# Stores of x move to ScalarE's queue, five chunks of layer 0 go first, and SyncE's loads are put in another order

## The chip, the cores and the metric

The kernel runs on the 8 cores of one Trainium2 chip, the same program on each, with 64 of the 512 samples per core and no traffic between cores. The metric is the device time in microseconds of the slowest core, as a median over runs. Engines are called PE (matmul), DVE (elementwise), ACT (activation functions), POOL and SP; a "queue" is an engine's stream of instructions, in which it also issues its DMAs and waits for semaphores. SP does nothing but wait and issue DMAs.

## The reference

```python
e = stack([tbl_f[ids[:, f]] for f in range(39)])       # x: (512, 39, 32)
hidden, finals = x, []
for i in range(3):                                     # W0 (39*39, 200), W1 and W2 (39*100, 200)
    z = einsum('bmd,bnd->bmnd', x, hidden).reshape(B, -1, 32)
    cur = relu(einsum('bcd,co->bod', z, W[i]) + b[i])  # 200 outputs
    if i < 2: hidden, direct = cur[:, :100], cur[:, 100:]
    else: direct = cur
    finals.append(direct)
z = concat(finals, axis=1).sum(-1)                     # (512, 400)
h = relu(concat([z, dense_ctx], 1) @ W_top1 + b_top1)
h = relu(h @ W_top2 + b_top2);  y = h @ W_top3
```

So each of three layers multiplies x with the layer's input, field by field, and mixes the products with a big matrix. Nearly all time goes into the products (DVE) and their mixing (PE).

## The kernel before

**Work and order.** A core's 64 samples are cut into 8 chunks of 8 samples (256 columns). A pass is one layer of one chunk. `PASSES` (line 71) fixes the order: first `LEAD` passes of layer 0 (chunks 0 to 3), then layer 1 and layer 0 in turn (layer 1 of chunk 0, layer 0 of chunk 4, layer 1 of chunk 1, ...), then the 8 passes of layer 2. A pass is cut into units of at most 7 tiles: a layer-0 pass is one unit (two for chunks 0 and 1), a pass of layer 1 or 2 is five units (7, 6, 7, 6 and 5 tiles). Units are numbered k = 0, 1, 2, ... over all passes; chunk 0 has units 0 and 1, chunk 1 has 2 and 3, chunk 2 has 4, chunk 3 has 5. All engines walk through the units in this order.

**One unit.** DVE makes the products z (`make_products`, L576), ACT rounds them to a high part (`make_hi`, L443), DVE subtracts to get the low part (`make_lo`, L590), and PE multiplies both parts with the weights (`mix_unit`, L658). DVE issues `make_products(k + 1)` before `make_lo(k)`. There are three buffers for z. Behind a pass's last unit come ACT's `copy_mix` (L450), DVE's `add_main` (L596), PE's `turn` (L676, a transposition), and three units later ACT's `activate` (L454) and `store_hidden` (L476), which writes the layer's output to DRAM for the next layer. PE has three places for results. Before the first unit of pass p it waits until pass p - 3 has been read, which for a layer-0 pass is the semaphore that `activate(p - 3)` raises.

**Weights.** The pieces of W1 (`FIRST_PIECE[1]` + 0 to 4; 7, 6, 7, 6 and 5 tiles of 200 columns, 126 or 128 rows, float32) are loaded raw and split into a high part by ACT (`split_hi`, L436) and a low part by DVE (`split_lo`, L543). `SPLIT_BEHIND` names the unit behind which each piece is split on both engines: pieces 0 to 4 behind units 4 to 8. On ACT the split stands right behind `make_hi(k)` and ahead of `activate`.

**How x gets in.** POOL gathers the rows of x by indirect DMA, three gathers per chunk (L421), into `gathered`. SP waits for a chunk's gathers and stores them to DRAM, `x_rows` (`store_x`, L286; for chunks 1 to 7 two DMAs, of 3 x 104 and 2 x 104 rows of 128 bytes). From there SP loads them back in the layout that the products need: `load_pairs(c)` for layer 0 (`x_own` L312 with 117 KB and `pairs` L320 with 819 KB), `load_fields` (L340) for layers 1 and 2, beside `load_hidden` (L330) for the layer's input. `wait_stored(0)` is the wait of SP until `store_hidden` of pass 0 has landed. SP works through all of it in one written order:

```python
load_mirror(sp, W0_PIECES - 1); store_x(0); load_pairs(0); store_x(1); store_x(2)
load_pairs(1); store_x(3); load_pairs(2); store_x(4); load_raw(sp, FIRST_PIECE[1])
load_pairs(3); store_x(5); load_fields(0, 0, 0, UNIT, 0); store_x(6)
load_raw(sp, FIRST_PIECE[1] + 1); store_x(7); wait_stored(0); load_hidden(0, 0, 0) ...
```

The mirror loaded here is the second half of W0's mirrored part. DVE adds it to W0 (`fold`) before it makes the first product.

Of the kernel before, what the change touches and what calls it, by code (L numbers as in the profile page):

```python
# [24 lines left out]
BATCH, FIELDS, DIM = 512, 39, 32  # L25
# [7 lines left out]
CHUNKS = OWN // CHUNK_BATCH  # L33
# [23 lines left out]
GATHERS = 3  # L57
GATHER_FIELDS = FIELDS // GATHERS
GATHER = GATHER_FIELDS * CHUNK_BATCH
# [7 lines left out]
TILES_OF = [PARTNER_TILES, sum(GRID_TILES), sum(GRID_TILES)]  # L67


LEAD = 4  # L70
PASSES = [(0, c) for c in range(LEAD)]
for chunk in range(CHUNKS):
    PASSES.append((1, chunk))
# [62 lines left out]
assert PASSES[0] == (0, 0) and PASS_OF[1, 0] not in HALVED and PASS_OF[2, 0] not in HALVED  # L136


SPLIT_BEHIND = {4 + n: FIRST_PIECE[1] + n for n in range(LAYER_PIECES)}
W2_PASSES = [PASS_OF[1, CHUNKS - 3], PASS_OF[1, CHUNKS - 2], PASS_OF[1, CHUNKS - 1]]  # L140
SPLIT_BEHIND |= {FIRST_UNIT[W2_PASSES[n // 2]] + 2 + 2 * (n % 2): FIRST_PIECE[2] + n for n in range(LAYER_PIECES)}


W2_BEHIND = {W2_PASSES[0]: (0, 1), W2_PASSES[1]: (2, 3), W2_PASSES[2]: (4,)}


PARTS = {0: 0, 1: 1, LAYER_PIECES - 1: 2}
# [3 lines left out]
def tower(nc, table, context_t, ids, identity, w0, w0_mirror, w1, w2, biases,  # L151
          w_top1, b_top1, w_top2, b_top2, w_top3, out):

    with ExitStack() as whole:
# [103 lines left out]
        def load_raw(engine, n):  # L258
            layer, first, count = PIECES[n]
            source = (w0, w1, w2)[layer][rows_of(layer, first), first:first + count]  # L260
            engine.dma_start(piece_raw(n), source).then_inc(raw_loaded[n], 16)

        def load_mirror(engine, n):
            _, first, count = PIECES[n]
            engine.dma_start(mirror[0:PAIR_ROWS, first:first + count], w0_mirror[:, first:first + count]
                             ).then_inc(mirror_loaded[n], 16)

        def turned(p):
            return mix[p % BANK_SLOTS][0:HIDDEN, :, 0:CHUNK]

# [7 lines left out]

        @block.sync
        def _(sp):  # L280
            def store_x(c):


                def store(first, count, row):
                    rows = x_rows[c, row:row + count * GATHER_FIELDS, :].rearrange("f (b d) -> (f b) d", d=DIM)
                    sp.dma_start(rows.rearrange("(q r) d -> r q d", r=GATHER),  # L286
                                 gathered[0:GATHER, c, first:first + count]).then_inc(x_stored[c], 16)

                if c > 0:
                    sp.wait_ge(gathered_chunk[c], 16 * GATHERS)  # L290
                    store(0, GATHERS, 0)
                    store(0, REPEATED_GATHERS, FIELDS)
                    return
                for q in range(GATHERS):
                    sp.wait_ge(gathered_first[q], 16)
                    if q < REPEATED_GATHERS:

                        first = x_rows[c, q * GATHER_FIELDS, :]
                        rows = bass.AP(tensor=first.tensor, offset=first.offset,
                                       ap=[[DIM, GATHER], [FIELDS * CHUNK, 2], [1, DIM]])  # L300
                        sp.dma_start(rows, gathered[0:GATHER, c, q:q + 1].to_broadcast([GATHER, 2, DIM])
                                     ).then_inc(x_stored[c], 16)
                    else:
                        store(q, 1, q * GATHER_FIELDS)

            def load_pairs(c):
                slot, p = c % PAIR_SLOTS, PASS_OF[0, c]
# [51 lines left out]
                load_fields(g, 1, 0, FIELD_TILES[1], 2)  # L359

            sp.dma_start(all_ids[0:GATHER], ids).then_inc(ids_loaded, 16)
            load_mirror(sp, W0_PIECES - 1)
            store_x(0)
            load_pairs(0)
            store_x(1)
            store_x(2)
            load_pairs(1)
            store_x(3)
            load_pairs(2)
            store_x(4)  # L370
            load_raw(sp, FIRST_PIECE[1])
            load_pairs(3)
            store_x(5)
            load_fields(0, 0, 0, UNIT, 0)
            store_x(6)
            load_raw(sp, FIRST_PIECE[1] + 1)
            store_x(7)
            wait_stored(0)
            load_hidden(0, 0, 0)
            load_fields(0, 0, UNIT, FIELD_TILES[0] - UNIT, 1)  # L380
            load_raw(sp, FIRST_PIECE[1] + 2)
            load_raw(sp, FIRST_PIECE[1] + 3)
            load_hidden(0, 1, 2)
            load_fields(0, 1, 0, FIELD_TILES[1], 2)
            load_raw(sp, FIRST_PIECE[1] + 4)
            sp.dma_start(mixed[HIDDEN:TOP1_ROWS], context_t).then_inc(context_loaded, 16)

            for p in range(PASS_OF[1, 0] + 1, len(PASSES)):
# [41 lines left out]
        def _(act):  # L430
            def split_hi(n):
                if n < W0_PIECES:
                    act.wait_ge(w0_folded, n + 1)
                else:
                    act.wait_ge(raw_loaded[n], 16)
                act.activation(piece_half(n, HI), piece_raw(n), ACT.Copy).then_inc(w_hi_made[n], 1)  # L436
# [54 lines left out]
                    last.then_inc(results_read[p % BANK_SLOTS], 1)  # L491


            for n in range(W0_PIECES):
                load_raw(act, n)
                if n < W0_PIECES - 1:
                    load_mirror(act, n)
            for tile, source in [(ident[:], identity), (bias[0:HIDDEN], biases), (top1_bias[:], b_top1)]:
                act.dma_start(tile, source).then_inc(small_loaded, 16)
            for n in range(W0_PIECES):  # L500
                split_hi(n)
            for k in range(len(UNITS)):
                make_hi(k)
                if k in SPLIT_BEHIND:
                    split_hi(SPLIT_BEHIND[k])
                for distance in range(TURNED_AFTER, TURNED_AFTER + 2 * CHUNK_BATCH // SUMS_AT_ONCE):
# [274 lines left out]
```

## Time and profile before

| | |
|---|---|
| median of 3 runs (lowest to highest) | 408.67 us (408.32 to 408.8) |
| the profiled execution, its own time | 408.8 us |
| its span, slowest core (core 6) | 406.0 us |
| spans of the 8 cores | 397.0 to 406.0 us |
| PE matmul busy | 357.9 us (88%) |
| DVE busy | 342.4 us (84%) |
| ACT busy | 217.7 us (54%) |
| POOL busy | 26.8 us (7%) |
| moved by DMA | 63.25 MB, 156 GB/s over the span |

The busy times are of core 6. All times of the trace are counted from the start of a core's span. The 2.8 us between the span and the execution's own time lie outside the program's instructions. The granted clock is TensorE's, as a share of its full 2.4 GHz.

### The profile page before, as it was taken

To read this page: it belongs to the slowest core of one execution; us is meant where nothing else is said; L and a number is where in the kernel's file an instruction comes from. 1 tells how busy PE (TensorE), PEld (TensorE's weight loads), DVE (VectorE), ACT (ScalarE), POOL (GpSimd) and SP (SyncE) were. 2 spreads that over 40 slices of the span, in tenths; PEclk is the share of its full clock that TensorE was granted. 3 is DMA by queue.
4 is the path that set the end of the run, shared out by engine and by line. 5 is a ranking of instruction groups with operands and counts; after the bars stand their busy time and mean duration, and the time that the engine had idled before them with its cause. 6 is when DMAs were issued, how large, how long until landed. Compare 5 with 4: busy or idle time off the path is not lost.

```text
span 406.0 us, 5986 instructions; the slowest of 8 cores (397.0 to 406.0 us)
## 1 busy us (share of the span) xinstructions
PE 357.9 (88%) x2406; PEld 352.0 (87%) x2406; DVE 342.4 (84%) x233; ACT 217.7 (54%) x510; POOL 26.8 (7%) x29
## 2 busy tenths in 40 slices
PE   0057666999999999999998999999999999999992
PEld 0056556999999999999998999999999999999980
DVE  0245659999999999999999999999999999999610
ACT  1012626538474654838484746576576757666620
POOL 4776000000000000000000000000000000000000
PEclk9996885999999999999999999999999999999996
DMA  4459779798986519487847272998536281800000
GB/s 141 110 130 255 194 176 240 231 233 200 240 225 192 151 56 243 142 218 193 224 107 227 53 239 68 246 213 200 172 101 199 72 237 42 259 2 0 2 0 0
DMA packets 23939, 63.25 MB, mean 156 GB/s; under 512 B 7143, under 2 KB 12811, under 8 KB 23809
## 3 DMA queue, kind: packets, MB, share of 16 engines
q1 hardware_dynamic: 20597, 59.83, 55.1%
q10 hardware_dynamic: 2548, 2.74, 2.2%
q0 software_dynamic: 768, 0.32, 0.8%
q8 instruction: 18, 0.29, 0.3%
q14 instruction: 8, 0.07, 0.1%
HBM read 60.70 MB, written 2.17 MB: 155 GB/s over the span
## 4 chain that ended last, share of the span: by engine, by line
PE 70%; DVE 12%; issue 7%; DMA 6%; SPq 2%; ACT 1%; DVEq 0%; ACTq 0%
PE mix L658 67%; DVE z L576 5%; DVE z_lo L590 4%; DMA w_raw<-w 3%; PE mix L676 2%; DMA hidden_rows<-activated 2%; DVE w_split L543 1%; DMA pairs<-x_rows 1%; PE mix L706 1%; DMA x_rows<-gathered 1%; SPq L286 0%; SPq L312 0%; SPq L320 0%; ACT activated L454 0%; ACT w_split L436 0%
## 5 line engine op out<-in xcount | busy, mean ns | idle before, releaser
L658 PE MATMUL mix<-w_split,z_hi 126*128 126x400 f32 (+4 forms) x1166 | 227.8, 346 | 26.0 <-issue 22.7
L658 PEld LDWEIGHTS mix<-w_split,z_hi 126*128 126x128 f32 (+2 forms) x1166 | 204.2, 193 | 26.6 <-issue 22.7
L443 ACT ACTIVATE z_hi<-z 126x1792 fp32r<-126x1792 f32 (+5 forms) x91 | 136.9, 1506 | 108.9 <-DVE z L576 92.9
L590 DVE TENSOR_TENSOR z_lo<-z,z_hi 126x1792 fp32r<-126x1792 f32 (+5 forms) x91 | 160.9, 1769 | 0.2 <-issue 0.2
L576 DVE TENSOR_TENSOR z<-fields,hidden 126x1792 f32<-126x1792 f32 (+3 forms) x81 | 144.7, 1786 | 13.2 <-PE mix L658 6.9
L658 PEld LDWEIGHTS mix<-w_split,z_lo 126*128 126x128 f32 (+2 forms) x1104 | 139.7, 196 | 16.0 <-DVE z_lo L590 12.2
L658 PE MATMUL mix<-w_split,z_lo 126*128 126x200 f32 (+2 forms) x1104 | 141.4, 279 | 13.0 <-DVE z_lo L590 9.7
L488 ACT ACTIVATE mix<-mix,bias 100x32 f32<-100x32 f32 x176 | 45.2, 260 | 0.2 <-PE mix L676 0.2
L450 ACT ACTIVATE copied<-mix 128x400 f32<-128x400 f32 x24 | 12.1, 504 | 49.4 <-PE mix L658 32.3
L488 ACT ACTIVATION_READ_ACCUMULATOR mix<-mix,bias 100x1 f32 x176 | 36.8, 209 | 0.0
L576 DVE TENSOR_TENSOR z<-pairs,x_own 117x1792 f32<-117x1792 f32 (+2 forms) x10 | 16.4, 1648 | 16.3 <-DMA pairs<-x_rows 15.4
L421 POOL DMA_INDIRECT gathered<-table,table_rows x24 | 26.4, 1099 | 7.3 <-issue 7.0
L436 ACT ACTIVATE w_split<-w_raw 126x1400 fp32r<-126x1400 f32 (+4 forms) x12 | 13.8, 1154 | 12.4 <-DMA w_raw<-w 6.4
L543 DVE TENSOR_TENSOR w_split<-w_raw,w_split 126x1400 fp32r<-126x1400 f32 (+4 forms) x12 | 16.2, 1350 | 1.7 <-ACT w_split L436 1.7
L596 DVE TENSOR_TENSOR copied<-mix,copied 128x400 f32<-128x400 f32 x23 | 13.1, 569 | 5.0 <-issue 4.1
L676 PE MATMUL mix<-ident,copied 128*100 128x128 f32 x96 | 15.4, 285 | 1.2 <-issue 1.0
L676 PEld LDWEIGHTS mix<-ident,copied 128*100 128x100 f32 x96 | 10.6, 133 | 1.5 <-issue 1.1
L454 ACT ACTIVATE activated<-mix,bias 100x256 f32<-100x256 f32 (+1 forms) x26 | 11.0, 463 | 0.9 <-PE mix L676 0.9
L538 DVE TENSOR_TENSOR w_raw<-w_raw,mirror 117x800 f32<-117x800 f32 (+1 forms) x2 | 1.8, 884 | 8.4 <-DMA mirror<-w_mirror 8.4
L618 DVE TENSOR_SCALAR activated<-mix,bias 100x128 f32<-100x128 f32 x2 | 0.6, 344 | 6.5 <-PE mix L676 6.5
L630 DVE TENSOR_TENSOR t<-mix,top_bias 64x256 f32<-64x256 f32 x1 | 0.4, 416 | 5.6 <-PE mix L706 5.6
L706 PE MATMUL mix<-top,t 128*64 128x256 f32 x8 | 3.4, 603 | 0.0
(17 smaller groups left out, 17.5 us busy)
## 6 DMA issues: line engine op xcount, KB each, us to landing
fields<-x_rows SPq DMA_DIRECT2D x16, 882.0 KB
fields<-x_rows SPq DMA_DIRECT2D x16, 756.0 KB
fields<-x_rows SPq DMA_DIRECT2D x16, 640.0 KB, 11.6
pairs<-x_rows SPq DMA_DIRECT2D x6, 819.0 KB
hidden<-hidden_rows SPq DMA_DIRECT2D x16, 252.0 KB
w_raw<-w SPq DMA_DIRECT2D x4, 689.1 KB
w_raw<-w SPq DMA_DIRECT2D x4, 590.6 KB
hidden<-hidden_rows SPq DMA_DIRECT2D x16, 128.0 KB, 9.3
```

What stands on the lines that cost most here:

```text
L421: pool.indirect_dma_start(out=gathered[0:GATHER, c, q, :], out_offset=None, in_=table, in_offset=bass.IndirectOffsetOnAxis(ap=table_rows[0 ...
L436: act.activation(piece_half(n, HI), piece_raw(n), ACT.Copy).then_inc(w_hi_made[n], 1)
L443: act.activation(z_hi[k % Z_SLOTS][area(k)], z[k % Z_SLOTS][area(k)], ACT.Copy).then_inc(hi_made, 1)
L450: act.activation(copied[:], mix[p % BANK_SLOTS][:, :, 0:MIX], ACT.Copy).then_inc(passes_copied, 1)
L454: return act.activation(out, turned(p)[:, blocks, P * half:P * (half + 1)], ACT.Relu, bias=bias[0:HIDDEN, PASSES[p][0], half:half + 1])
L488: last = act.activation(place, place, ACT.Relu, bias=bias[0:HIDDEN, layer, half:half + 1], accum_out=mixed[0:HIDDEN, part, CHUNK_BATCH * c ...
L543: dve.tensor_tensor(piece_half(n, LO), piece_raw(n), piece_half(n, HI).bitcast(F32), ALU.subtract).then_inc(w_lo_made[n], 1)
L576: dve.tensor_tensor(z[k % Z_SLOTS][rows, tiles], many, one.unsqueeze(1).to_broadcast([rows.stop, tiles.stop, CHUNK]), ALU.mult).then_inc(p ...
L590: dve.tensor_tensor(z_lo[k % Z_SLOTS][area(k)], z[k % Z_SLOTS][area(k)], z_hi[k % Z_SLOTS][area(k)].bitcast(F32), ALU.subtract).then_inc(l ...
L596: dve.tensor_tensor(copied[:], mix[p % BANK_SLOTS][:, :, MIX:2 * MIX], copied[:], ALU.add).then_inc(totals_made, 1)
L658: mm = pe.matmul(place[:, b, 0:len(halves) * MIX], part[k % Z_SLOTS][rows, i, P * b:P * (b + 1)], w[layer][rows, halves[0]:halves[-1] + 1, ...
L676: last = pe.transpose(turned(p)[:, b, P * half:P * (half + 1)], copied[:, b, HIDDEN * half:HIDDEN * (half + 1)], ident[:])
```

## The change

`LEAD` becomes 5, so that layer 0 of chunk 4 comes before layer 1 of chunk 0. Unit 6 is now layer 0 of chunk 4, and layer 1 of chunk 0 has units 7 to 11. W1's pieces 0 to 4 are split behind units 5 to 9. The stores of x for chunks 1 to 7 leave SP's queue for ACT's: chunk 1 behind `split_hi(1)`, chunk c from 2 to 7 behind `make_hi(c - 1)`. SP keeps the store of chunk 0. SP's second mirror load comes behind that store, its loads of pairs come one after another with W1's piece 0 behind those of chunk 1, and W1's piece 1 comes behind `wait_stored(0)` and the loads of chunk 0's hidden rows and fields. ACT issues its three small loads behind `split_hi(0)`.

```diff
-LEAD = 4
+LEAD = 5
-SPLIT_BEHIND = {4 + n: FIRST_PIECE[1] + n for n in range(LAYER_PIECES)}
+SPLIT_BEHIND = {5 + n: FIRST_PIECE[1] + n for n in range(LAYER_PIECES)}
+STORED_BEHIND = {c - 1: c for c in range(2, CHUNKS)}
...
+        def store(engine, c, first, count, row):
+            rows = x_rows[c, row:row + count * GATHER_FIELDS, :].rearrange("f (b d) -> (f b) d", d=DIM)
+            engine.dma_start(rows.rearrange("(q r) d -> r q d", r=GATHER),
+                             gathered[0:GATHER, c, first:first + count]).then_inc(x_stored[c], 16)
...
             sp.dma_start(all_ids[0:GATHER], ids).then_inc(ids_loaded, 16)
+            store_first_x()
             load_mirror(sp, W0_PIECES - 1)
-            store_x(0)
             load_pairs(0)
-            store_x(1)
-            store_x(2)
             load_pairs(1)
-            store_x(3)
+            load_raw(sp, FIRST_PIECE[1])
             load_pairs(2)
-            store_x(4)
-            load_raw(sp, FIRST_PIECE[1])
             load_pairs(3)
-            store_x(5)
+            load_pairs(4)
             load_fields(0, 0, 0, UNIT, 0)
-            store_x(6)
-            load_raw(sp, FIRST_PIECE[1] + 1)
-            store_x(7)
             wait_stored(0)
             load_hidden(0, 0, 0)
             load_fields(0, 0, UNIT, FIELD_TILES[0] - UNIT, 1)
-            load_raw(sp, FIRST_PIECE[1] + 2)
-            load_raw(sp, FIRST_PIECE[1] + 3)
+            for n in range(1, LAYER_PIECES - 1):
+                load_raw(sp, FIRST_PIECE[1] + n)
             load_hidden(0, 1, 2)
             load_fields(0, 1, 0, FIELD_TILES[1], 2)
-            load_raw(sp, FIRST_PIECE[1] + 4)
+            load_raw(sp, FIRST_PIECE[1] + LAYER_PIECES - 1)
...
+            def store_x(c):
+                act.wait_ge(gathered_chunk[c], 16 * GATHERS)
+                store(act, c, 0, GATHERS, 0)
+                store(act, c, 0, REPEATED_GATHERS, FIELDS)
...
+            split_hi(0)
             for tile, source in [(ident[:], identity), (bias[0:HIDDEN], biases), (top1_bias[:], b_top1)]:
                 act.dma_start(tile, source).then_inc(small_loaded, 16)
-            for n in range(W0_PIECES):
-                split_hi(n)
+            split_hi(1)
+            store_x(1)
             for k in range(len(UNITS)):
                 make_hi(k)
+                if k in STORED_BEHIND:
+                    store_x(STORED_BEHIND[k])
                 if k in SPLIT_BEHIND:
                     split_hi(SPLIT_BEHIND[k])
```

## Rows read from the trace of the kernel before

**Rows 1.** The cores' spans and mean granted clocks, the fastest and the slowest.

```profile
core 4: 397.0 us, clock 0.977
core 6: 406.0 us, clock 0.962
```

**Rows 2.** Core 6, chain that ended last: start, duration, what.

```profile
10.49 2.35 DMA x_rows<-gathered
...
43.77 6.30 DMA hidden_rows<-activated
...
51.78 11.75 DMA w_raw<-w
...
65.70 6.78 PE mix L658 x28
```

**Rows 3.** Core 6, stretches: length, busy PE PEld DVE ACT POOL, clock, DMA share, GB/s.

```profile
22.70:25.50 2.80, 2.80 (x9) 2.77 (x10) 1.10 (x1) 0.58 (x1) 2.19 (x3) 1.00 0.30 34
30.00:36.00 6.00, 4.51 (x17) 4.49 (x17) 3.44 (x4) 1.06 (x1) 4.71 (x4) 0.51 0.92 266
36.00:42.00 6.00, 4.01 (x24) 3.42 (x24) 3.38 (x3) 3.18 (x4) 1.96 (x2) 0.93 0.88 230
42.00:46.00 4.00, 2.62 (x14) 2.28 (x13) 1.94 (x1) 2.24 (x4) 0.00 (x0) 1.00 0.91 223
65.70:72.70 7.00, 7.00 (x33) 6.95 (x33) 6.62 (x6) 6.09 (x7) 0.00 (x0) 0.62 0.88 258
72.70:176.90 104.20, 104.20 (x721) 104.19 (x719) 102.62 (x70) 57.90 (x114) 0.00 (x0) 1.00 0.71 188
176.90:221.80 44.90, 43.48 (x291) 42.24 (x289) 44.87 (x29) 27.98 (x53) 0.00 (x0) 1.00 0.70 195
```

**Rows 4.** Core 6, SP's DMA issues: start, time from first to last issue, what.

```profile
15.54 7.38 SPq L286 DMA_DIRECT2D x_rows<-gathered  x4
22.97 0.82 SPq L312 DMA_DIRECT2D x_own<-x_rows  x1
...
42.25 0.78 SPq L286 DMA_DIRECT2D x_rows<-gathered  x2
43.07 0.42 SPq L261 DMA_DIRECT2D w_raw<-w  x1
...
74.86 0.80 SPq L330 DMA_DIRECT2D hidden<-hidden_rows  x1
```

**Rows 5.** Core 6, ACT in order of time; brackets hold idle time before, and releaser.

```profile
49.87 1.20 ACT L436 ACTIVATE w_split<-w_raw 126x1200 fp32r<-126x1200 f32 x1 [2.05 <-DMA w_raw<-w]
...
63.56 1.37 ACT L436 ACTIVATE w_split<-w_raw 126x1400 fp32r<-126x1400 f32 x1 [4.38 <-DMA w_raw<-w]
64.83 0.82 ACT L454 ACTIVATE activated<-mix,bias 100x256 f32<-100x256 f32 x2
...
65.73 0.29 ACTq L476 DMA_DIRECT2D hidden_rows<-activated  x1
```

**Rows 6.** Core 6, DVE in order of time.

```profile
57.36 2.02 DVE L590 TENSOR_TENSOR z_lo<-z,z_hi 117x1792 fp32r<-117x1792 f32 x1
59.30 0.57 DVE L596 TENSOR_TENSOR copied<-mix,copied 128x400 f32<-128x400 f32 x1
...
60.11 1.40 DVE L543 TENSOR_TENSOR w_split<-w_raw,w_split 126x1200 fp32r<-126x1200 f32 x1
...
81.79 2.01 DVE L576 TENSOR_TENSOR z<-pairs,x_own 117x1792 f32<-117x1792 f32 x1
```

**Rows 7.** Core 6, waits from 66 to 390 us: total, times, longest.

```profile
PE mix L658 <- DVE z_lo L590: 1.4, 3, 1.0
```

**Rows 8.** DMA issues of the whole span by size, each in KB of 1,024 bytes.

```profile
fields<-x_rows SPq DMA_DIRECT2D x16, 882.0 KB
...
pairs<-x_rows SPq DMA_DIRECT2D x6, 819.0 KB
...
w_raw<-w SPq DMA_DIRECT2D x4, 590.6 KB
```

More of the change, by code:

```diff
@@ L280, in _, with store_first_x @@
         def _(sp):
[L281 to L293, printed above, removed]
+            def store_first_x():
+                c = 0
                 for q in range(GATHERS):
@@ L303, in store_x @@
                     else:
-                        store(q, 1, q * GATHER_FIELDS)
+                        store(sp, c, q, 1, q * GATHER_FIELDS)
             def load_pairs(c):
```

## The prediction

> **What bounds the kernel now.** I read the cores' spans first. They differ by 9 us between cores that run the same program on as much data [rows 1], so something before the steady part must differ; I work on core 6, which sets the time. The chain that ended last shows what: until 65.70 us it jumps between DMAs, stores and short operations, and from 65.70 on it is almost only PE [rows 2]. The stretches confirm it. From 65.70 to 176.90 PE is busy throughout, and from 176.90 to 221.80 it lacks 1.42 us [rows 3]; in the whole time from 66 to 390 us it waits 1.4 us for DVE [rows 7]. So every microsecond by which the unbroken part starts earlier comes off the end, as far as DVE can follow. DVE nearly can't: it is busy 102.62 of 104.20 us and 44.87 of 44.90 us in those stretches [rows 3].
>
> What holds the start back is a queue. PE begins unit 6 at 65.70 (28 matmuls at a granted clock of 0.62 over the first 7.00 us [rows 3]). It needs a place for results, which `activate(1)` frees. That stands on ACT behind the split of W1's piece 2, which waits for a load until 63.56; then come 1.37 us of split and 0.82 us of activation [rows 5]. The load was issued at 51.78 and took 11.75 us [rows 2], because SP stood before that until the first hidden rows were stored, 6.30 us from 43.77 [rows 2]. Earlier SP stood too: between its stores of chunks 1 and 2 it waited for gathers, so the pairs of chunk 1 were issued only at 22.97 [rows 4], and the DMA engines moved 34 GB/s around that time [rows 3].
>
> **The change part by part.** The amount of work on PE, DVE and ACT stays the same. What changes is which unit stands where in the head, and when data comes.
>
> *The new gate.* Unit 6 is now layer 0 of chunk 4 and still needs `activate(1)`, but at k = 6 that now stands behind the split of W1's piece 1, not 2. So the question is when piece 1 lands.
>
> *When the pairs of chunk 1 are issued.* ACT can store chunk 1 about when SP does now, 15.54 [rows 4], since `split_hi(1)` ahead of it waits only for the second mirror. That load is issued behind the store of chunk 0, about 11 us, with 274 KB, while the DMA engines have little else to do; DVE has nothing to do then until the pairs of chunk 0 arrive, so I cost its delay at nothing. Without this cover it would cost up to the some 10 us by which the load is later. A store on idle engines lands in 2.35 us [rows 2], which lets SP issue the pairs of chunk 1 at 15.54 + 1.0 (two issues) + 2.35 = 18.9. The other bound is today's 22.97. The pairs of chunk 0 are in flight at the same time and will slow the store, so I take the middle, 20.5, rounded down.
>
> *What must flow from then until piece 1 has landed.* SP's new order puts ahead of it four times pairs with `x_own`, (819 + 117) x 4 = 3,744 KB; piece 0, 126 x 1,400 x 4 bytes = 689 KB; the first fields, 882 KB; hidden rows, 252 KB; the other fields, 756 KB; piece 1 itself, 591 KB (three of these sizes stand in [rows 8], the others follow from their shapes). Together 6,914 KB = 7.08 MB. Stores of x (six of 65 KB), gathers (six of 39 KB) and one hidden store (100 KB) add 0.74 MB, which makes 7.82 MB. While the queues were full, from 30 to 46 us, the engines moved (266 x 6 + 230 x 6 + 223 x 4) / 16 = 242 GB/s [rows 3], so this takes 32.3 us. From an issue until data flows I take 2.5 us, about the slack stretch after 22.97 [rows 3, 4]. Piece 1 lands at 20.5 + 2.5 + 32.3 = 55.3. The same rule applied to before gives 22.97 + 2.5 + 5.66 MB / 242 GB/s = 48.9 for piece 1 there, and the split began at 49.87 [rows 5]; so it is about 1 us kind.
>
> *PE's side.* 55.3 + 1.20 for the split [rows 5] + 0.82 = 57.3, against 65.70: 8.4 us earlier. What PE has left from unit 6 on is the same sum of matmuls in both kernels (one pass of layer 0 is exchanged with the place of layer 1's first), and I assume the same low clock at the start. For this the next gate must hold as well: pass 5 needs `activate(2)` behind piece 2, which flows 689 KB / 242 GB/s = 2.9 us after piece 1; unit 6 alone covers that.
>
> *DVE's side.* In its queue `add_main(3)` stands ahead of `split_lo` of piece 1 and waits for ACT's copy (0.5 us behind the activation): 57.3 + 0.5 + 0.57 + 1.40 [rows 6] = 59.8. Before, that split ended at 61.5 [rows 6], so this is only 1.7 us earlier. But by then DVE has done more: the products and low parts of chunk 4's layer-0 unit (2.01 + 2.02) and one `add_main` (0.57) [rows 6], 4.6 us. That is 6.3 us ahead. It has idle time to close as well, 0.38 + 1.58 + 0.03 = 2.0 us up to 221.80 [rows 3], but a new wait of some 1.2 us for unit 6's end before `add_main(4)`. DVE's side thus gives 6.3 to 7.1 us; as the smaller of the two sides it decides. I take 6.8, as most of the idle time should go once PE isn't behind.
>
> *ACT's queue.* It gets 14 DMA issues of some 0.4 us each and seven waits for gathers. Behind each wait stand the split, `activate`, `copy_mix` and the next `make_hi`, for which DVE and PE wait. Chunk 2's gathers were in before 22.9 [rows 4], about when ACT comes to its store behind `make_hi(1)`; chunks 3 to 5 leave more room. Chunk 6's gathers were in by 42.25 at the latest [rows 4], and ACT reaches that store at about 40, behind `make_hi(5)`; a stall of 2 us there, with chunk 7's behind it, ends long before 55.3, so it costs nothing unless piece 1 comes much earlier. SP loses the issues of 14 stores, some 6 us of its queue, which was mostly waiting anyway.
>
> *Stores beside SP's loads.* Today a store stands in the same DMA queue as the loads. On ACT's queue it shares the engines with them. The nearest row is the hidden store issued at 65.73, when the engines moved 258 GB/s: SP could issue the load that waits for it only at 74.86 [rows 3 to 5], 9.1 us for 100 rows, where an idle store of x took 2.35 [rows 2]. A store of x has 520 short rows. Bounds for each: 2.4 us and about 9 us, or the time until SP's earlier loads have drained. The Trainium skill ("DMA: Bandwidth & Descriptors", Queues, rings and completion order) says that each DMA engine goes round its queues one packet of several descriptors at a time; by that a store of short rows needs only a few turns and the low end would hold, as in the second case below. The trace of before has no store of x on that queue to show it.
>
> **Sum.** The profiled execution took 408.8 us (span 406.0 + 2.8), 0.1 above the median. 408.8 - 6.8 = 402.0 us.
>
> **The rivals.** *(a) Fast stores, 0.22.* Pairs of chunk 1 go at 18.9 and the engines hold 266 GB/s: piece 1 at 18.9 + 2.5 + 29.4 = 50.8, 4.5 us earlier than forecast, and DVE's side gives 10.8 to 11.3: about 398. For it speaks how idle the engines are around 22 us; against it that 223 to 230 GB/s are as frequent as 266.
>
> *(b) One late store, 0.14.* Store 4 stands behind `make_hi(3)`, and that behind `copy_mix(0)`, which waits for unit 1 on PE. It is issued at some 31 us, under the pairs of chunks 2 and 3. If it lands only when these have drained, 2.35 + 2.5 = 4.9 us pass in which no load flows before the pairs of chunk 4. Piece 1 lands at 60.2, the gain falls to 1.9 us: 406.9.
>
> *(c) The transfers are the bound anyway, 0.06.* Pairs of chunk 1 at 22.97 as now, at 223 GB/s: 22.97 + 2.5 + 35.1 = 60.6, and DVE's side leaves 1.5 us: about 407.5, at the edge of what can be told from no change. In the Trainium skill (same page, Issuing engines are not separate DMA queues) moving DMAs to another issuer saves only issue time. Against this case stand 34 GB/s [rows 3]: SP's order, not the engines, was in the way.
>
> *(d) Slower, 0.08.* The store of every one of chunks 2, 3 and 4 waits for a drained queue, since SP keeps loads in flight ahead of each: 3 x 4.9 = 14.6 us without flow. Piece 1 would land at 69.9, and the kernel takes 402.0 + 14.6 = 416.6. It decides from 6.8 us of such gaps on, more than one late store. Against it: ACT issues stores 2 and 3 one or two units before SP needs them.
>
> **How the numbers follow.** The forecast has 0.50, with a range of its own of 399.5 to 404.5 (piece 1 between 53 and 58). The whole range takes in most of (a) and part of (b): 396.5 to 406.5, leaving (d), (c) and the far half of (b). Differences within 0.2% (0.8 us) can't be told from no change. Faster: 0.50 + 0.22 + 0.14 + half of (c) = 0.89; the same: 0.04; slower: 0.07.
>
> **What would show it.** On the slowest core: pairs of chunk 1 issued near 20.5 and no earlier than 18; the ACT split of 126x1200 near 55.3; PE's unit 6 (now 117 rows) at 57 and no stretch of PE waits over 2 us from there to 390; DVE without idle time from 60 to about 215. GB/s of 230 to 260 from 23 to 55 without a hole; a hole of 2 us or more ahead of a load of pairs is (b) or (d). The prediction is wrong in mechanism if PE's gate is another than `activate(1)`, if DVE isn't the tighter side, or if ACT's wait for gathers of chunk 6 or 7 holds PE.

## The result, and the profile after

The changed kernel takes 417.5 us (median of 4 runs) against 408.7 us before. The ratio is 1.0172, with a 95% interval of 1.0126 to 1.0219: it is slower, where 402.0 us was forecast. All ratios leave out executions in a second, slower state, here one of 460 us, in which the cores of one die had a clock of 0.80 to 0.82. The profiled execution took 417.67 us, its slowest core, 4, has a span of 414.7 us. PE and DVE are busy for as long as before (358.3 and 342.6 us). All that was lost was lost by 80 us, most of it before PE's unbroken part begins.

The chain that ended last, core 4: start, duration, what. It answers to [rows 2].

```profile
23.45 3.36 DMA x_rows<-gathered
...
27.69 12.13 DMA pairs<-x_rows
...
44.36 11.94 DMA hidden_rows<-activated
...
57.98 11.34 DMA w_raw<-w
...
71.32 7.07 PE mix L657 x28
```

Four transfers stand in the way now, each of the last three over 11 us long, and PE's unbroken part starts at 71.32, where it was 65.70. The stretches of the same core say why transfers are late. Columns as in [rows 3]; the last number is GB/s. The last line is the whole stretch over which the prediction's sum runs.

```profile
20.00:25.00 5.00, 1.56 (x5) 1.58 (x6) 3.39 (x3) 1.79 (x2) 3.78 (x5) 1.00 0.33 63
25.00:30.00 5.00, 4.89 (x19) 4.53 (x17) 0.00 (x0) 0.00 (x0) 3.78 (x5) 1.00 0.85 182
...
35.00:40.00 5.00, 4.02 (x24) 3.67 (x22) 0.38 (x2) 0.35 (x1) 2.57 (x3) 0.87 0.70 170
40.00:45.00 5.00, 2.21 (x10) 2.20 (x11) 2.74 (x2) 2.67 (x4) 0.00 (x0) 0.81 0.39 54
45.00:50.00 5.00, 2.84 (x12) 2.50 (x10) 1.41 (x1) 0.27 (x1) 0.00 (x0) 0.84 0.87 294
50.00:55.00 5.00, 2.40 (x11) 2.40 (x12) 4.54 (x4) 2.96 (x2) 0.00 (x0) 0.50 0.81 260
55.00:60.00 5.00, 5.00 (x31) 4.99 (x31) 4.83 (x5) 2.10 (x2) 0.00 (x0) 0.82 0.21 33
60.00:65.00 5.00, 1.35 (x13) 1.10 (x11) 3.37 (x2) 0.00 (x0) 0.00 (x0) 0.86 0.97 256
...
25.28:69.30 44.02, 24.79 (x120) 23.46 (x118) 22.31 (x17) 10.28 (x11) 10.16 (x10) 0.78 0.74 191
```

There are two holes in the flow, 54 GB/s from 40 to 45 us and 33 GB/s from 55 to 60, and between them the engines are full. Each hole ends where SP gets to issue again, as SP's issues show (columns as in [rows 4]):

```profile
22.78 0.78 SPq L309 DMA_DIRECT2D x_own<-x_rows  x1
...
26.83 0.82 SPq L309 DMA_DIRECT2D x_own<-x_rows  x1
...
40.50 0.78 SPq L309 DMA_DIRECT2D x_own<-x_rows  x1
...
42.15 0.78 SPq L309 DMA_DIRECT2D x_own<-x_rows  x1
...
44.07 0.80 SPq L337 DMA_DIRECT2D fields<-x_rows  x1
56.31 0.80 SPq L327 DMA_DIRECT2D hidden<-hidden_rows  x1
...
57.98 1.70 SPq L264 DMA_DIRECT2D w_raw<-w  x3
```

SP issued the pairs of chunk 2 from 26.83 and then nothing until 40.50, when the store of chunk 3 had landed; it issued fields at 44.07 and then nothing until 56.31, when the hidden rows were stored. W1's piece 1 is the first of the three loads at 57.98. The stores are on ACT's queue (ACT in order of time):

```profile
16.45 0.83 ACTq L273 DMA_DIRECT2D x_rows<-gathered  x2
...
31.76 1.06 ACT L434 ACTIVATE z_hi<-z 117x1024 fp32r<-117x1024 f32 x1 [7.74 <-DVE z L575]
31.77 1.43 ACTq L273 DMA_DIRECT2D x_rows<-gathered  x2
...
41.91 1.03 ACTq L273 DMA_DIRECT2D x_rows<-gathered  x2
...
44.36 0.30 ACTq L467 DMA_DIRECT2D hidden_rows<-activated  x1
...
69.33 1.20 ACT L427 ACTIVATE w_split<-w_raw 126x1200 fp32r<-126x1200 f32 x1 [10.37 <-DMA w_raw<-w]
70.44 0.82 ACT L445 ACTIVATE activated<-mix,bias 100x256 f32<-100x256 f32 x2
```

SP came to its wait for the store of chunk 3 at 28.5. That store was issued only at 31.77, because it stands behind `make_hi(2)`, for which ACT waited 7.74 us while the pairs of chunk 1 were on their way. It let SP go on at 40.50, 8.7 us later. The first hidden store went at 44.36 and let SP go on at 56.31, 11.9 us later, against 6.3 before [rows 2]. The split of piece 1 and the activation behind it are the gate that was forecast; only they come at 69.33, not at 55.3.

### The profile page after: what moved, and what is told of

Read it like the earlier page. It is cut to its first block, busy times and chain, and to the rows that moved or that the text cites. A ratio compares the mean times of both kernels' runs of the same rounds, so it can differ in the third digit from the quotient of the medians.

```text
span 414.7 us, 5986 instructions; the slowest of 8 cores (407.8 to 414.7 us)
## 1 busy us (share of the span) xinstructions
PE 358.3 (86%) x2406; PEld 351.1 (85%) x2406; DVE 342.6 (83%) x233; ACT 217.8 (53%) x510; POOL 26.3 (6%) x29
## 4 chain that ended last, share of the span: by engine, by line
PE 65%; DVE 15%; DMA 9%; issue 4%; another core or an unknown queue 2%; ACT 1%; SPq 1%; POOL 1%; ACTq 0%; DVEq 0%
PE mix L657 61%; DVE z L575 6%; DVE z_lo L589 5%; DMA w_raw<-w 3%; DVE w_split L542 2%; DMA hidden_rows<-activated 2%; PE mix L675 2%; DMA pairs<-x_rows 2%; DMA all_ids<-ids 1%; DMA gathered<-table,table_rows 1%; PE mix L705 1%; ACT z_hi L434 1%; POOL gathered L412 1%; ACT activated L445 0%
## 5 line engine op out<-in xcount | busy, mean ns | idle before, releaser
L434 ACT ACTIVATE z_hi<-z 126x1536 fp32r<-126x1536 f32 (+5 forms) x91 | 136.8, 1504 | 101.2 <-DVE z L575 94.6
L589 DVE TENSOR_TENSOR z_lo<-z,z_hi 126x1536 fp32r<-126x1536 f32 (+5 forms) x91 | 160.8, 1768 | 0.3 <-issue 0.3
L441 ACT ACTIVATE copied<-mix 128x400 f32<-128x400 f32 x24 | 12.1, 505 | 54.7 <-PE mix L657 32.3
L575 DVE TENSOR_TENSOR z<-pairs,x_own 117x1792 f32<-117x1792 f32 (+2 forms) x10 | 16.4, 1647 | 18.7 <-remote 8.0
L445 ACT ACTIVATE activated<-mix,bias 100x256 f32<-100x256 f32 (+1 forms) x26 | 10.9, 458 | 0.7 <-PE mix L675 0.7
## 6 DMA issues: line engine op xcount, KB each, us to landing
fields<-x_rows SPq DMA_DIRECT2D x16, 640.0 KB, 12.4
```

Source lines behind the costliest of these rows:

```text
L434: act.activation(z_hi[k % Z_SLOTS][area(k)], z[k % Z_SLOTS][area(k)], ACT.Copy).then_inc(hi_made, 1)
L441: act.activation(copied[:], mix[p % BANK_SLOTS][:, :, 0:MIX], ACT.Copy).then_inc(passes_copied, 1)
L445: return act.activation(out, turned(p)[:, blocks, P * half:P * (half + 1)], ACT.Relu, bias=bias[0:HIDDEN, PASSES[p][0], half:half + 1])
L575: dve.tensor_tensor(z[k % Z_SLOTS][rows, tiles], many, one.unsqueeze(1).to_broadcast([rows.stop, tiles.stop, CHUNK]), ALU.mult).then_inc(p ...
L589: dve.tensor_tensor(z_lo[k % Z_SLOTS][area(k)], z[k % Z_SLOTS][area(k)], z_hi[k % Z_SLOTS][area(k)].bitcast(F32), ALU.subtract).then_inc(l ...
```

## The experiments

All ratios are to the kernel before, on the same chip, with 95% intervals. In all of them the matmuls, the products and the bytes that are loaded stay the same.

| run | ratio | interval |
|---|---|---|
| the changed kernel | 1.0172 | 1.0126 to 1.0219 |
| piece 1 ahead of the wait | 1.0056 | 1.0019 to 1.0093 |
| all stores back on SP | 1.0085 | 1.0056 to 1.0114 |
| before, stores on ACT alone | 1.0057 | 1.0021 to 1.0092 |
| before, five chunks alone | 0.9936 | 0.9906 to 0.9966 |
| stores 5 to 7 behind the hidden store | 1.0183 | 1.0107 to 1.0260 |
| stores 2 to 4 earlier | 1.0131 | 1.0064 to 1.0197 |
| five chunks, piece 2 early too | 0.9981 | 0.9952 to 1.0011 |
| piece 1 ahead, stores 2 to 4 earlier | 1.0030 | 0.9992 to 1.0068 |
| five chunks, hidden store early | 0.9953 | 0.9931 to 0.9974 |
| five chunks, hidden store and piece 2 early | 1.0027 | 0.9998 to 1.0057 |
| more rows in the stores on ACT | 1.0243 | 1.0194 to 1.0293 |
| stores 2 to 4 earlier, SP's loads wait | 1.0130 | 1.0088 to 1.0172 |

### Taking the change apart

**Piece 1 ahead of the wait.**

```diff
             load_fields(0, 0, 0, UNIT, 0)
+            load_raw(sp, FIRST_PIECE[1] + 1)
             wait_stored(0)
...
-            for n in range(1, LAYER_PIECES - 1):
+            for n in range(2, LAYER_PIECES - 1):
```

> The changed kernel, with one line of SP's order moved: W1's piece 1 is loaded ahead of the wait for the first hidden rows (as in the kernel before), not behind them. Theory A (piece 1's place behind that wait made the gate late): the transfer fills the hole from 55 to 60 us (33 GB/s), piece 1 lands near 59, PE's unit 6 starts near 61 and not at 71.3, and the kernel takes about 407 us. Theory B (the stores of x on ACT's queue are slow beside SP's loads, and everything behind them is late whatever SP's order): hidden rows land later still, by the 2.4 us that piece 1 takes, and the time stays at 414 to 417 us.

1.0056, 410.0 us, which is about 1.2% or 5 us better than the changed kernel. So theory A holds for the larger part of what was lost, but not for the 10 us that it claimed. Core 1 of that run, not its slowest, shows the next gate:

```profile
59.90 2.79 PE L658 MATMUL mix<-w_split,z_hi 117*128 117x400 f32 x14
...
68.16 4.37 PE L658 MATMUL mix<-w_split,z_hi 126*128 126x400 f32 x12 [3.48 <-ACT activated L446]
```

Unit 6 (117 rows) starts at 59.90, and over the cores of this run at 56.1 to 64.3, where those of the changed kernel had it at 65.0 to 71.6. But unit 7 (126 rows) waits until 68.16, for the activation behind the split of piece 2, which ACT could begin at 66.01. Piece 2 is still behind the wait.

**All stores back on SP.** `store_x(c)` stands ahead of `load_pairs(c)` in SP's queue, with the rest of the changed order left as it is.

```diff
             load_pairs(0)
+            store_x(1)
+            store_x(2)
             load_pairs(1)
             load_raw(sp, FIRST_PIECE[1])
+            store_x(3)
             load_pairs(2)
+            store_x(4)
             load_pairs(3)
+            store_x(5)
             load_pairs(4)
+            store_x(6)
             load_fields(0, 0, 0, UNIT, 0)
+            store_x(7)
...
-            store_x(1)
             for k in range(len(UNITS)):
                 make_hi(k)
-                if k in STORED_BEHIND:
-                    store_x(STORED_BEHIND[k])
```

> The changed kernel with all stores of x back on SP's queue, each ahead of the pairs that need it; five chunks of layer 0 still lead and W1's piece 1 is still behind the wait for hidden rows. Theory B (stores on ACT's queue are slow): each store lands within some 3 to 5 us, the first hidden store in about 6 us and not 12, PE's unit 6 starts near 63 and the kernel takes about 409 us. Theory A (only piece 1's place counts): unit 6 still starts near 70 and the time stays at 416 to 418 us.

1.0085, 411.1 us: the stores' place on ACT costs about 0.9%. SP could load hidden rows 8.6 us after their store on the slowest core and 3.2 to 8.6 on all, against 9.4 to 12.4 in the changed kernel. The hole from 40 to 45 us is gone (258 GB/s). The one of SP's wait for hidden rows is still there, as piece 1 is behind it, and PE's unit 6 starts at 64.95. Core 6, two stretches:

```profile
45.00:50.00 5.00, 1.53 (x10) 1.20 (x8) 5.00 (x4) 2.96 (x2) 0.00 (x0) 0.92 0.89 242
50.00:55.00 5.00, 5.00 (x27) 4.98 (x27) 4.80 (x5) 2.10 (x2) 0.00 (x0) 0.73 0.40 64
```

The landing itself was no quicker, against the 3 to 5 us that theory B expected. The same core, the store of chunk 3, now on SP, and the load that waits for it:

```profile
25.91 1.67 SPq L273 DMA_DIRECT2D x_rows<-gathered  x2
...
35.51 0.82 SPq L314 DMA_DIRECT2D x_own<-x_rows  x1
```

From the first issue to the load are 9.6 us, and SP stood there for the last 1.6. On cores 3 and 5, where SP had to wait as well, they are 10.9 and 10.0 us. What this order won for chunk 3 is the earlier issue, 25.91 for 31.77: on ACT the store waited behind `make_hi(2)`, on SP it doesn't.

**The stores on ACT alone, in the kernel before.** Four chunks lead, W1's pieces keep their places.

```diff
             load_pairs(0)
-            store_x(1)
-            store_x(2)
             load_pairs(1)
...
-            store_x(7)
             wait_stored(0)
...
             for n in range(W0_PIECES):
                 split_hi(n)
+            store_x(1)
             for k in range(len(UNITS)):
                 make_hi(k)
+                if 1 <= k < CHUNKS - 1:
+                    store_x(k + 1)
```

> The kernel before with one part of the change: the stores of x for chunks 1 to 7 are on ACT's queue, four chunks lead, W1's pieces keep their places. Theory B: stores of chunks 3 and 4 take 7 to 9 us and the first hidden store about 12, so PE's unit 6 starts some 4 to 6 us later than in the kernel before and the time is 412 to 415 us. Theory A: piece 1 is ahead of the wait here, so nothing is lost and SP's earlier loads gain; 405 to 409 us.

1.0057. This part alone makes the kernel slower, by 0.2 to 0.9%. It is about half of what theory B expected, and theory A's gain didn't come. On the slowest core, 4, the engines moved 113 GB/s from 30 to 35 us and 74 GB/s from 40 to 45, two holes where the kernel before had 223 to 266 GB/s in the neighbouring stretches [rows 3].

**Five chunks alone, in the kernel before.** `LEAD = 5`, the splits one unit later, and `load_pairs(4)` behind `store_x(5)` on SP.

```diff
-LEAD = 4
+LEAD = 5
-SPLIT_BEHIND = {4 + n: FIRST_PIECE[1] + n for n in range(LAYER_PIECES)}
+SPLIT_BEHIND = {5 + n: FIRST_PIECE[1] + n for n in range(LAYER_PIECES)}
...
             store_x(5)
+            load_pairs(4)
             load_fields(0, 0, 0, UNIT, 0)
```

> The kernel before with one part of the change: five chunks of layer 0 lead, the pairs of chunk 4 are loaded behind the store of chunk 5 and ahead of the first fields; all stores stay on SP. Theory A and B alike expect a gain: W1's piece 1 lands 3.9 us later than in the kernel before (936 KB at 242 GB/s), at about 54, and as unit 6 now waits for piece 1 and not for piece 2, PE starts it near 56 and not at 65.7; DVE limits the gain to about 7 us, 402 us. Theory C (the 936 KB more in the head are the loss): 409 us or more.

0.9936, 405.9 us: faster, clear of the interval, by about a third of what was expected. The gate moved as forecast and a new one took its place. Core 3, PE's units 6 and 7:

```profile
55.16 2.79 PE L659 MATMUL mix<-w_split,z_hi 117*128 117x400 f32 x14
61.42 3.31 PE L659 MATMUL mix<-w_split,z_lo 117*128 117x200 f32 x14 [3.46 <-DVE z_lo L591]
...
66.97 4.47 PE L659 MATMUL mix<-w_split,z_hi 126*128 126x400 f32 x14 [1.39 <-ACT activated L455]
```

Unit 6 starts at 55.16, as expected for 56. But its low part has to wait for DVE until 61.42, because in DVE's queue `make_lo(6)` stands behind the products of unit 7, which need the hidden rows (the store was issued at 45.83, SP's load at 53.19). Then unit 7 waits for the activation behind piece 2, split at 64.81. There is one more wait that the prediction didn't weigh: with the stores on SP, SP waits for gathers. From 26 to 60 us it stood for them for 2.2 to 13.9 us, depending on the core (4.0 on core 3), and on cores 0 and 4 it waited for them and not at all for the first hidden rows. No run took this wait away with nothing else changed.

The parts, each measured by a run of its own, are -0.64% for five chunks, +0.57% for stores on ACT and +1.16% for piece 1 behind the wait, together 1.09 of the 1.72% measured. Seen from the changed kernel, stores on ACT cost 0.9%. What is left over, 0.3 to 0.6%, lies within the intervals, or in the other places of SP's order (piece 0 ahead of the pairs of chunk 2, the mirror), or in the parts' effect on each other.

### Why a store on ACT's queue lands late

**The hidden store ahead of the store of chunk 5.** The stores of chunks 5, 6 and 7 move from behind `make_hi(k)` to the end of the same unit's work.

```diff
                 make_hi(k)
-                if k in STORED_BEHIND:
+                if k in STORED_BEHIND and STORED_BEHIND[k] < 5:
                     store_x(STORED_BEHIND[k])
...
                 if ends_pass(k - 1):
                     copy_mix(UNITS[k - 1][0])
+                if k in STORED_BEHIND and STORED_BEHIND[k] >= 5:
+                    store_x(STORED_BEHIND[k])
```

> The changed kernel, with the stores of chunks 5, 6 and 7 moved on ACT's queue from right behind make_hi of units 4, 5 and 6 to the end of the same unit's work, so that the first hidden store is issued ahead of the store of chunk 5. In the changed kernel the hidden store took 11.9 us. Theory B1 (the hidden store waits in ACT's DMA queue behind the 520 short rows of the store before it): it now lands in 6 to 8 us, SP's wait ends some 4 us earlier, W1's piece 1 lands 4 us earlier and the kernel takes about 413 us. Theory B2 (it is slow because SP's loads fill the engines, 260 to 294 GB/s at that time, whoever is ahead of it in its own queue): it still takes 10 to 12 us and the time stays at 416 to 417 us.

1.0183, no gain. SP's wait after the hidden store shrank a little, to 8.5 to 11.2 us over the cores (9.4 to 12.4 before this edit), and the kernel's time not at all. What stood ahead of the hidden store in ACT's own queue explains at most 1 or 2 of its 12 us.

**Stores 2 to 4 one unit earlier.**

```diff
-STORED_BEHIND = {c - 1: c for c in range(2, CHUNKS)}
+STORED_BEHIND = {0: 2, 1: 3, 2: 4, 4: 5, 5: 6, 6: 7}
```

> The changed kernel, with the stores of chunks 2, 3 and 4 one unit earlier on ACT (behind make_hi of units 0, 1 and 2). The store of chunk 3 was issued at 31.8 us in the changed kernel, though its gathers had landed before 24 us. Theory D (the stores are late because they stand behind make_hi, which waits for the pairs of the chunk before: a loop through the DMA queues): store 3 goes at about 24, the pairs of chunk 3 are issued some 6 us earlier than at 40.5, the hole from 40 to 45 us (54 GB/s) is gone and the kernel takes about 412 us. Theory B2 (a store beside SP's loads lands when these have drained): the issue is earlier, the landing is not, less than 2 us are won; 415 to 417 us.

1.0131. Together with the edit that puts piece 1 ahead of the wait (both diffs as shown) it gave 1.0030:

> The changed kernel with both repairs that leave the stores on ACT: W1's piece 1 ahead of the wait for hidden rows, and the stores of chunks 2 to 4 one unit earlier. If the two costs are separate and add (theory A and theory D both hold), it takes about 404 to 406 us, below the kernel before. If the stores' slowness beside SP's loads stays (theory B2), it takes what the first repair alone takes, 409 to 411 us.

The first is between what the theories said; the second, 410.1 us, is what theory B2 expected. Neither gain is clear of the intervals of its neighbour. The trace is clearer. Core 4 of the run with the earlier stores alone, not its slowest but the same core as above, ACT's store of chunk 3 and SP's issues:

```profile
22.33 1.12 ACTq L273 DMA_DIRECT2D x_rows<-gathered  x2
```

```profile
22.23 0.82 SPq L309 DMA_DIRECT2D x_own<-x_rows  x1
23.10 0.79 SPq L317 DMA_DIRECT2D pairs<-x_rows  x1
34.70 0.78 SPq L309 DMA_DIRECT2D x_own<-x_rows  x1
```

Issued at 22.33, 9.4 us earlier than in the changed kernel, the store still held SP until 34.70: 12.4 us, where it was 8.7. SP went on 5.8 us earlier, and 3.6 us of the earlier start were lost again beside the pairs of chunk 1, piece 0 and the pairs of chunk 2, 2.6 MB.

**More rows.** ACT stores 832 rows per chunk instead of 520, the additional ones to DRAM that nobody reads.

```diff
-                sp.wait_ge(x_stored[c], 16 * (2 if c else GATHERS))
+                sp.wait_ge(x_stored[c], 16 * 3)
...
                 store(act, c, 0, REPEATED_GATHERS, FIELDS)
+                store(act, c, 0, GATHERS, X_ROWS)
```

> The changed kernel with the suspected cost enlarged: ACT stores 312 rows more per chunk from 1 to 7, to a place in DRAM that nobody reads, so 832 rows of 128 bytes instead of 520; SP waits for them too. Theory B3 (each short row takes its turn behind rows of SP's loads, so the price goes by rows): stores that took 8.7 us take up to 14, the first hidden store is later by 5 us or more, and the kernel takes 424 us or more. Theory B2 (a store lands when SP's earlier loads have drained, whatever its rows): the landings move by 1 us or so each, and the kernel takes 417 to 420 us.

1.0243, which is 0.7% above the changed kernel, though the two intervals overlap. On the slowest core, 3, store 3 was issued at 30.13 and SP went on at 38.57, 8.4 us for 832 rows against 8.7 for 520; over all cores it was 6.8 to 8.4 us against 6.7 to 8.7. The hidden store held SP for 13.5 us against 11.9 (2.6 to 13.5 over the cores against 9.4 to 12.4). By rows the first would have been 8.7 x 1.6 = 14 us, and the hidden store 5 us later or more. So if rows cost something, it is far less than their share, and theory B3 falls.

**SP's loads wait for the stores.** On top of the stores of chunks 2 to 4 one unit earlier, SP holds piece 0 and the pairs of chunk 2 back until the stores of chunks 2 and 3 have landed.

```diff
-STORED_BEHIND = {c - 1: c for c in range(2, CHUNKS)}
+STORED_BEHIND = {0: 2, 1: 3, 2: 4, 4: 5, 5: 6, 6: 7}
...
             load_pairs(1)
+            for c in (2, 3):
+                sp.wait_ge(x_stored[c], 16 * 2)
             load_raw(sp, FIRST_PIECE[1])
```

> The changed kernel with the stores of chunks 2 to 4 one unit earlier (1.3% slower than the kernel before when alone), and SP now waits until the stores of chunks 2 and 3 have landed before it issues W1's piece 0 and the pairs of chunk 2, so that only the pairs of chunk 1 are in flight beside them. In that earlier run store 3 was issued at 25 us and landed near 36, 11 us, beside piece 0 and the pairs of chunk 2. Theory B2 (a store on ACT's queue lands when SP's earlier loads have drained): with 1.6 MB fewer loads beside it, it lands by 31 us, within 6 us, and the pairs of chunk 3 are issued near 33 and not at 37 to 40; SP's loads start later in exchange, so the kernel's time moves little, 412 to 415 us. Rival (the store is slow for itself, on ACT's queue, by its 520 short rows or its two DMAs): it still takes 9 to 11 us, the pairs of chunk 2 are issued only at 36, and the kernel takes 417 us or more.

1.0130, as without this edit. Core 4, the store of chunk 3 on ACT and what SP issued when it had landed:

```profile
22.50 0.79 ACTq L273 DMA_DIRECT2D x_rows<-gathered  x2
```

```profile
29.48 0.35 SPq L264 DMA_DIRECT2D w_raw<-w  x1
...
31.58 0.78 SPq L309 DMA_DIRECT2D x_own<-x_rows  x1
```

The same store, on the same core and issued at nearly the same time (22.33 and 22.50), took 12.4 us with piece 0 and the pairs of chunk 2 in flight, and 7.0 us without them. Over the eight cores it took 7.3 to 13.0 us with them, 10.7 or more on seven of the eight, and 3.5 to 7.2 us without. So much of a store's time is that of SP's loads issued ahead of or beside it. It isn't the "within 6 us" of theory B2 on every core, and the pairs of chunk 1 were still in flight, but the rival's 9 to 11 us are excluded. The pairs of chunk 3 went at 31.58 instead of 34.70, but the loads that had waited came later, and the time stayed.

### A version that beats both

Five chunks with all stores on SP was the one to build on.

**Piece 2 ahead of the wait as well.**

```diff
             store_x(7)
+            load_raw(sp, FIRST_PIECE[1] + 2)
             wait_stored(0)
...
-            load_raw(sp, FIRST_PIECE[1] + 2)
             load_raw(sp, FIRST_PIECE[1] + 3)
```

> Five chunks lead, all stores on SP (as in the run with this part alone, 0.6% faster than the kernel before), and W1's piece 2 is loaded ahead of the wait for hidden rows as well. In that run the engines moved only 85 GB/s from 50 to 55 us while SP waited, and unit 7 on PE waited for the activation behind piece 2. If the gate is the last weight piece behind that wait, piece 2 lands some 5 us earlier, about 58, unit 7 starts 3 to 5 us earlier and the kernel takes 401 to 403 us. If hidden rows and fields are the gate instead (their loads now queue behind 689 KB more), the time stays at 405 to 407 us.

0.9981, 408.1 us, no measurable gain over the kernel before. The second reading, that hidden rows are the gate, is the nearer one, though the time is 1 us above its range. On the slowest core, 5, the products of unit 7 waited until 59.32 for hidden rows:

```profile
59.32 2.02 DVE L577 TENSOR_TENSOR z<-fields,hidden 126x1792 f32<-126x1792 f32 x1 [4.03 <-DMA hidden<-hidden_rows]
```

**The hidden store of pass 0 earlier.** `activate(0)` and `store_hidden(0)` leave unit 4's work.

```diff
-                        if p == 0:
-                            act.wait_ge(small_loaded, 16 * 3)
-                        activate(p)
-                    if distance == TURNED_AFTER + (p > 0) and layer < 2:
+                        if p > 0:
+                            activate(p)
+                    if distance == TURNED_AFTER + 1 and p > 0 and layer < 2:
...
                 if ends_pass(k - 1):
                     copy_mix(UNITS[k - 1][0])
+                if k == 3:
+                    act.wait_ge(small_loaded, 16 * 3)
+                    activate(0)
+                    store_hidden(0)
```

> Five chunks lead and all stores are on SP (the part that alone was 0.6% faster than the kernel before), and ACT does the activation and the hidden store of pass 0 at the end of unit 3's work, ahead of make_hi of unit 4, which waits for the pairs of chunk 2. If SP's wait for hidden rows is what holds the head back, the hidden store is issued near 38 us and not near 45, the hole from 50 to 55 us is gone and the kernel takes 401 to 403 us. If the transfers themselves are the limit by now, it stays at 405 to 406 us.

0.9953, 405.5 us, the same within the intervals as five chunks alone. On the slowest core, 5, SP's hole is indeed gone:

```profile
45.00:50.00 5.00, 2.65 (x12) 2.65 (x13) 3.98 (x4) 2.96 (x2) 0.00 (x0) 0.70 0.89 218
50.00:55.00 5.00, 5.00 (x22) 4.96 (x21) 5.00 (x5) 2.10 (x2) 0.00 (x0) 0.61 0.96 228
55.00:60.00 5.00, 4.44 (x32) 4.19 (x31) 2.84 (x3) 3.01 (x5) 0.00 (x0) 1.00 1.04 227
```

With 218 to 228 GB/s throughout, little is left to fill on this core. That the transfers alone set the head's length now isn't shown: on cores 4 and 7 the engines still moved 129 and 167 GB/s from 50 to 55 us, SP stood waiting for gathers for 1.1 to 10.8 us from 26 to 60 us, and on core 5 it waited 1.7 us more for the hidden rows.

Both edits together:

> As the run with the early activation of pass 0, with W1's piece 2 ahead of the wait for hidden rows as well. That piece alone won nothing (its run took as long as the kernel before, as the products of unit 7 then waited for hidden rows). If both gates count, together they give 400 to 402 us; if the wait for hidden rows is the only one, it equals the run with the early activation alone; if piece 2 only pushes hidden rows back, it is slower than that by up to 2.9 us (689 KB).

1.0027, slower than without piece 2's move by 0.7%, which is its third case. No version is better than five chunks alone, 0.64% below the kernel before and 2.3% below the changed one.

## Why the prediction was wrong

**The bound and the gate were right.** PE's unbroken part sets the time, and what opened it was `activate(1)` behind the split of W1's piece 1. The start on PE moved by 71.32 - 65.70 = 5.6 us, the end of the span by 414.7 - 406.0 = 8.7 us, and the difference is DVE, the tighter side as forecast:

```profile
71.69 0.57 DVE L595 TENSOR_TENSOR copied<-mix,copied 128x400 f32<-128x400 f32 x1 [6.10 <-ACT copied L441]
72.18 1.40 DVE L542 TENSOR_TENSOR w_split<-w_raw,w_split 126x1200 fp32r<-126x1200 f32 x1
...
79.46 0.57 DVE L595 TENSOR_TENSOR copied<-mix,copied 128x400 f32<-128x400 f32 x1 [2.27 <-ACT copied L441]
```

The low split of piece 1 ended at 73.6 and not at 61.5, 12.1 us later. Less the 4.6 us of work that DVE had already done, plus the new wait of 2.3 us (1.2 forecast), less about 1.0 us that it had waited there before, this makes 8.8. From 90 to 231 us DVE is busy 139.37 of 141.0 us.

**The step that failed is "what must flow from then until piece 1 has landed".** It divided 7.82 MB by 242 GB/s, as if the engines never ran empty, and so priced both waits of SP at nothing: that for the stores of x and that for the first hidden rows. Piece 1 landed at 69.3, not 55.3, 14.0 us late. Of these, 2.3 us are the later issue of the pairs of chunk 1 (22.78 for 20.5). From 2.5 us behind that issue, 25.28, to 69.30 the engines moved 191 GB/s, or 8.41 MB, which at 242 GB/s would have taken 34.8 us and not 44.0: 9.3 us were lost in rate. The two holes are nearly all of that: from 40 to 45 us 5 x (242 - 54) / 242 = 3.9 us, from 55 to 60 us 4.3 us; what the thinner stretches from 25 to 30 and from 35 to 40 lost, 1.2 and 1.5 us, the fuller ones for the most part gave back. The last 2.4 us are 0.59 MB that the sum didn't have. Which bytes they are wasn't separated; pieces 2 and 3, issued right behind piece 1, are what comes to mind.

**The hidden rows.** I had asked of piece 1 how many bytes stand ahead of it, and not which wait stands ahead. In the kernel before it was issued ahead of `wait_stored(0)` and flowed while SP waited; the diff put it behind. Moving that one line back gave 1.2% and was the largest single effect.

**The stores beside SP's loads.** The prediction had the right row for it, 9.1 us for a hidden store beside full queues [rows 4, 5], and called 2.4 to 9 us the bounds, but then the sum contained neither end. Measured on core 4: 6.3 us for the store of chunk 1 beside the pairs of chunk 0 (16.45 to 22.78), which, with an issue 0.9 us later than assumed, is why those of chunk 1 missed 20.5; 3.7 us for that of chunk 2, where SP's loads had hardly begun to flow (23.11 to 26.83; 2.7 to 8.0 over the cores); 8.7 for that of chunk 3; 11.9 for the hidden store. The prediction took such a price for one of ACT's queue. In the run with all stores on SP it was 9.6 us on that queue too; what ACT's queue added for chunk 3 was a later issue. The Trainium skill ("DMA: Bandwidth & Descriptors", Queues, rings and completion order) has the engines go round their queues packet by packet, and I had drawn from it that short rows land fast. The runs show that they don't here: 520 and 832 rows took nearly the same time beside full queues, and the time went by what SP had in flight.

**What was right.** The late mirror cost nothing that can be seen: DVE's fold of it was done at 16.4, and the pairs of chunk 0 came at 20.98 (20.2 before). It did hold ACT's split and so the store of chunk 1 until 16.45, 0.9 us later than assumed. ACT's waits for gathers cost nothing either; ACT came to chunk 6's store at 50.65 with its rows long there. Five chunks in the lead was a gain, 0.64% for an expected 1.7%. The term was too large because a second gate stood close behind the first, at piece 2 and the hidden rows. The prediction had the two pieces 2.9 us of flow apart, which holds where both stand behind SP's wait; with piece 1 ahead of that wait and piece 2 behind it I should have counted the wait as well.

**The rivals.** Case (d), at 0.08, had the sum almost to the point (piece 1 at 69.9, 416.6 us) and the right kind of mechanism, time without flow. That the number came out is luck in part. Its three holes were to be ahead of the pairs of chunks 2, 3 and 4. The trace has one of them, ahead of chunk 3's, with chunk 4's right behind at 42.15; the larger hole is the wait for hidden rows, which no case named. What was held against (d), that ACT issues stores 2 and 3 before SP needs them, failed for store 3: SP waited for it from 28.5, and it was issued at 31.77. The other rule of the Trainium skill, that another issuer saves only issue time (same page, Issuing engines are not separate DMA queues), I had set aside because of the 34 GB/s in [rows 3]. Here the outcome was worse than that rule says: the pairs of chunk 1 were issued at 22.78 as against 22.97, so nothing was won there, and the stores came later.

**What stays open.** How the engines share their time between two full queues wasn't measured; the runs show only that a store's landing follows the loads in flight and hardly its rows. The sum of the parts leaves 0.3 to 0.6% of the loss unassigned. Why the hidden store held SP for 11.9 us in the changed kernel and for 8.6 with the stores on SP was not isolated, and the wait of SP for gathers wasn't tested by itself.

## What to carry to other kernels

When loads are reordered, list the waits that each load is moved behind, not only the bytes: a queue that only issues DMAs is as late as its latest wait, and a load that doesn't depend on that wait belongs ahead of it, where it fills the time. A small store that many loads depend on isn't hurried by a queue of its own, if the other queue keeps the DMA engines full, and on an engine that also computes it is issued only when the work ahead of it is done. After a gate has been moved, look for the next one behind it before counting the whole distance as gain.

## What the runs showed of the hardware

All times are from a store's first issue until SP could issue the load that waits for it. A store of 520 rows of 128 bytes on ACT's queue took 2.7 to 8.0 us over the cores with the pairs of one chunk and piece 0 just issued (3.7 on core 4), 3.5 to 7.2 us beside one chunk of pairs, and 7.3 to 13.0 us with 1.6 MB more in flight (7.0 and 12.4 on core 4). With 832 rows it took 6.8 to 8.4 us where 520 rows had taken 6.7 to 8.7. On SP's own queue, behind loads, it took 9.6 to 10.9 us on the three cores where SP had to wait for it. The first hidden store, 100 rows of 1,024 bytes, held SP until 3.9 to 7.5 us after its issue over the cores of the kernel before and until 9.4 to 12.4 us after it in the changed one.
